# The third norm's factor moved behind the projection of the windowed attention

**Profile.** How to read it: one execution, slowest core, us unless ns; L and a number is a source line. 1 busy time by engine, 2 the same in 40 slices (tenths; PEclk the granted TensorE clock), 3 DMA queues, 4 the chain that set the end, 5 groups by cost and what they waited for, 6 DMA issues and landing times.

```text
span 117.2 us, 2108 instructions; the slowest of 8 cores (115.9 to 117.2 us)
## 1 busy us (share of the span) xinstructions
PE 103.4 (88%) x746; PEld 84.9 (72%) x746; DVE 84.6 (72%) x239; ACT 59.2 (50%) x131; POOL 33.4 (28%) x71
## 2 busy tenths in 40 slices
PE   6997998698989898989989969989876999899991
PEld 4766877676667567979979847859766798678870
DVE  5733658796877978899999996357997951474761
ACT  5051017947626432499978884715078175113800
POOL 7500677000000000089996772006303600000000
PEclk9999999999999999999999999999999999999998
DMA  3999999800000000000000000000000000000001
GB/s 76 115 276 268 335 307 318 305 19 0 0 6 0 0 0 0 0 3 0 8 0 0 0 0 0 6 0 3 0 0 0 0 6 0 0 0 6 0 0 45
DMA packets 1420, 6.16 MB, mean 53 GB/s; under 512 B 305, under 2 KB 770, under 8 KB 1154
## 3 DMA queue, kind: packets, MB, share of 16 engines
q1 hardware_dynamic: 1266, 5.90, 17.9%
q10 hardware_dynamic: 144, 0.13, 0.4%
HBM read 5.90 MB, written 0.13 MB: 51 GB/s over the span
## 4 chain that ended last, share of the span: by engine, by line
PE 48%; DVE 35%; ACT 8%; issue 6%; POOL 1%; DVEq 0%; ACTq 0%
PE bank L615 8%; DVE z_s L1061 6%; PE bank L354 4%; PE bank L450 3%; DVE negmax L943 3%; PE bank L477 3%; PE bank L673 3%; DVE Kp L938 3%; PE bank L608 2%; DVE stats L971 2%; PE bank L715 2%; PE bank L560 2%; DVE Qs L935 1%; PE bank L442 1%; ACT ET L783 1%
## 5 line engine op out<-in xcount | busy, mean ns | idle before, releaser
L354 PE MATMUL bank<-drive_in 128*128 128x256 bf16 x192 | 26.5, 282 | 1.1 <-DVE drive_in L876 1.1
L330 POOL TENSOR_TENSOR h_s<-ET 128x256 f32<-128x256 f32 x25 | 17.6, 729 | 33.4 <-ACT ET L837 33.4
L837 ACT ACTIVATE ET<-z_s,l2w 128x512 f32<-128x512 f32 x32 | 20.3, 710 | 3.6 <-DVE z_s L1061 3.6
L354 PEld LDWEIGHTS bank<-drive_in 128*128 128x128 bf16 x192 | 19.0, 101 | 4.1 <-DVE drive_in L876 1.1
L615 PE MATMUL bank<-h_s,W 128*128 128x256 f32 x64 | 17.6, 386 | 1.8 <-DVE h_s L1049 1.4
L1061 DVE TENSOR_TENSOR z_s<-bank,PB 128x1024 f32<-128x1024 f32 (+1 forms) x17 | 18.6, 1150 | 0.0
L615 PEld LDWEIGHTS bank<-h_s,W 128*128 128x128 f32 x64 | 10.5, 189 | 3.6 <-DVE h_s L1049 2.5
L608 PE MATMUL bank<-XN_C,W_hi 128*128 128x256 f32 x32 | 12.6, 394 | 0.0
L943 DVE TENSOR_REDUCE negmax<-bank 128x2 f32<-128x512 f32 (+1 forms) x16 | 8.5, 585 | 1.9 <-PE bank L419 1.2
L610 PE MATMUL bank<-XN_lo,W_hi 128*128 128x256 f32 x32 | 8.9, 283 | 0.0
L608 PE MATMUL bank<-XN_C,W_lo 128*128 128x256 f32 x32 | 8.9, 278 | 0.0
(11 more groups left out here) (252 smaller groups left out, 200.3 us busy)
## 6 DMA issues: line engine op xcount, KB each, us to landing
W<-in_W SPq DMA_DIRECT2D x2, 2048.0 KB, 15.2
exw<-in_exw SPq DMA_DIRECT2D x1, 836.0 KB, 19.2
l3w<-in_l3w SPq DMA_DIRECT2D x1, 304.0 KB, 5.0
l1w<-in_l1w SPq DMA_DIRECT2D x1, 256.5 KB, 4.8
xs<-in_x ACTq DMA_DIRECT2D x1, 128.0 KB, 2.5
out<-out_s SPq DMA_DIRECT2D x1, 128.0 KB, 1.7
wd<-in_wd SPq DMA_DIRECT2D x1, 64.5 KB, 2.7
Sdown<-in_Sdown SPq DMA_DIRECT2D x1, 32.0 KB, 20.6
```

What stands on the lines that cost most here:

```text
L330: nc.gpsimd.tensor_tensor(h_s[:, f % H_RING, :], g_s[:, f % G_RING, 0, :], g_s[:, f % G_RING, 1, :], ALU.add).then_inc(s_hp, 1)
L354: nc.tensor.matmul(bank[b][:, 0:N], drive_in[:, 0:P], drive_in[:, :], start=True, stop=True)
L837: nc.scalar.activation(g_s[:, f % G_RING, :, :], z_s[:, f // 2 % Z_RING, f % 2, :, :], ACT.Gelu, bias=b1[:, f:f + 1]).then_inc(s_g, 1)
```

**Starting point.**

- time, median of 3 runs: 118.99 us (118.65 to 119.20)
- the profiled execution's own time: 118.97 us
- its span on the slowest core: 117.2 us (other cores from 115.9)
- PE / VectorE / ScalarE / GpSimd busy: 88% / 72% / 50% / 28% of the span
- chain that ended last: PE 48%, VectorE 35%, ScalarE 8%, issue 6%
- granted TensorE clock, mean over the cores: 0.996 to 1.0

**Computes.**

```python
def _ln_t(v, eps=1e-05):
    m = jnp.mean(v, axis=-1, keepdims=True)
    s = jnp.var(v, axis=-1, keepdims=True)
    return (v - m) / jnp.sqrt(s + eps)
...
    def _rms_norm(x, w):
        norm = jax.lax.rsqrt(jnp.mean(x * x, axis=-1, keepdims=True) + EPS)   # EPS = 1e-06
        return x * norm * w
...
    q = (h @ W_q).reshape(Bx, Tx, H, C)
    k = (h @ W_k).reshape(Bx, Tx, H, C)
    v = (h @ W_v).reshape(Bx, Tx, H, C)
    q = _rms_norm(q, q_norm_w)
    k = _rms_norm(k, k_norm_w)
...
t = t + _L2_ffn_ref(_ln_t(t), ...)
t = t + _L3_attn_ref(_ln_t(t), ...)
```

**Modification.** TensorE makes centred channels directly: it multiplies `centring` = I - 1/128 with y_s, and adds the turned residual rows R[1], which have their mean taken off already. The two 128-token halves go separately, the first copied out by VectorE and the second by ScalarE, and go into the projection without the norm's factor. The mean and variance of the rows are still taken, from a second product. The factor 1/sqrt(var + 1e-5) is worked out in the same steps as the 32 factors of the heads (34 columns then) and multiplies the values as they are copied to `vall`; for queries and keys it cancels in the head norm, but for the small constant, which is scaled with the variance (`rms_eps`). The drives `ln2` go from 20 to 2, `ln2_turned` goes (3), and the load of ScalarE's table for Exp moves behind the squares.

```diff
@@ DRIVE
-    ... "ln2": 20, "ln2_turned": 3,
+    ... "ln2": 2,
@@ GpSimd, at the start
+                link(nc.gpsimd.tensor_scalar(centring[:, :], ident[:, :], 1.0 / P, None, ALU.subtract))
@@ TensorE, project
                     for t in range(NT):
+                        if L == 3:
+                            pe.wait_ge((s_xn[2], s_xc[2])[t], 1)
                         nc.tensor.matmul(bank[QK_BANKS[t]][:, 0:2 * P], xn_c[:, T(t)], W[:, 0:2 * P], start=(L == 3), stop=True).then_inc(s_qk[L], 1)
+                        if L == 3 and t == 0:
+                            residual_rows(1)
@@ TensorE, between the experts and the projection
-                for t in range(NT):
-                    nc.tensor.matmul(bank[(2, 6)[t]][:, 0:P], ident[:, :], XN_T[1][:, t, :], start=True, stop=False)
-                pe.wait_ge(s_ys, 1)
-                for t in range(NT):
-                    nc.tensor.matmul(bank[(2, 6)[t]][:, 0:P], y_s[:, T(t)], ident[:, :], start=False, stop=True).then_inc(s_y2, 1)
-
-
-                turn_xn(2, bank[7], 0)
+                pe.wait_ge(s_zero, 4 + len(shift))
+                for t in range(NT):
+                    nc.tensor.matmul(bank[XC_BANKS[t]][:, 0:P], R[1][:, t, :], ident[:, :], start=True, stop=False)
+                    nc.tensor.matmul(bank[R2_BANKS[t]][:, 0:P], ident[:, :], XN_T[1][:, t, :], start=True, stop=False)
+
+                def centred(t):
+                    pe.wait_ge(s_ys, t + 1)
+                    nc.tensor.matmul(bank[XC_BANKS[t]][:, 0:P], centring[:, :], y_s[:, T(t)], start=False, stop=True).then_inc(s_xT[2], 1)
+
+                def residual_rows(t):
+                    nc.tensor.matmul(bank[R2_BANKS[t]][:, 0:P], y_s[:, T(t)], ident[:, :], start=False, stop=True).then_inc(s_y2, 1)
+
+                centred(0)
+                residual_rows(0)
+                centred(1)
+                drive("ln2", 2)
                 pe.wait_ge(s_l3w, 16)
-                pe.wait_ge(s_R[2], 1)
                 project(3, XN_C[2], Wqkv3)
@@ ScalarE, attention (after its copies of the turned queries and keys)
+                    if L == 3:
+                        for t in range(NT):
+                            nc.scalar.activation(vall[:, t, :, 0:HD], bank[V3_BANK][:, T(t)].rearrange("p (h d) -> p h d", d=HD), ACT.Copy,
+                                                 scale=rstd[:, NT * 2 * HEADS + t:NT * 2 * HEADS + t + 1]).then_inc(s_v[L], 1)
@@ ScalarE
-                nc.scalar.activation(y_s[:, :], bank[7][:, 0:N], ACT.Identity, bias=b2two[:, :]).then_inc(s_ys, 1)
-                load_table(ACT.Exp)
-                keep_residual(2, (2, 6))
-
-                keep_xn(2, 7)
+                for t in range(NT):
+                    nc.scalar.activation(y_s[:, T(t)], bank[7][:, T(t)], ACT.Identity, bias=b2two[:, :]).then_inc(s_ys, 1)
+                act.wait_ge(s_xT[2], 2)
+                nc.scalar.copy(XN_C[2][:, T(1)], bank[XC_BANKS[1]][:, 0:P]).then_inc(s_xc[2], 1)
                 for t in range(NT):
                     act.wait_ge(s_qk[3], t + 1)
                     nc.scalar.activation(sq[:, t, :], bank[QK_BANKS[t]][:, 0:2 * P], ACT.Square).then_inc(s_sq, 1)
                     nc.scalar.copy(xq[:, t, :], bank[QK_BANKS[t]][:, 0:2 * P]).then_inc(s_raw, 1)
-                keep_v(3)
+                keep_residual(2, R2_BANKS)
+                load_table(ACT.Exp)
+                act.wait_ge(s_vp[3], 1)
@@ VectorE
-                layer_norm(2, [bank[b][:, 0:P] for b in (2, 6)], lambda t: dve.wait_ge(s_y2, t + 1))
+                dve.wait_ge(s_xT[2], 1)
+                nc.vector.tensor_copy(XN_C[2][:, T(0)], bank[XC_BANKS[0]][:, 0:P]).then_inc(s_xn[2], 1)
+                moments(2, [bank[b][:, 0:P] for b in R2_BANKS], lambda t: dve.wait_ge(s_y2, t + 1), slice(NT * 2 * HEADS, NT * 2 * HEADS + NT))
+                link(nc.vector.tensor_scalar(rms_eps[:, :], mvs[2][:, :, 1], 1e-5, -0.5 * 1e-6, ALU.add, ALU.mult))
...
-                link(nc.vector.tensor_scalar(vneg[:, 0:NT * heads], vneg[:, 0:NT * heads], -0.5 / HD, -0.5 * 1e-6, ALU.mult, ALU.add),
+                sums = vneg[:, 0:NT * heads].rearrange("p (t g) -> p t g", t=NT)
+                link(nc.vector.scalar_tensor_tensor(sums, sums, -0.5 / HD, rms_eps[:, :, None].broadcast_to([P, NT, heads]), ALU.mult, ALU.add),
                      lambda: cosines(1))
-                for k, step in enumerate(rsqrt_steps(NT * heads)):
+                for k, step in enumerate(rsqrt_steps(NT * heads + NT)):
                     link(step(), rotated if k == 3 else None)
```

More of the change, by code:

```diff
@@ L42 @@
 MAX_GROUPS = ((0, 1, 2), (3, 4, 5), (6, 7))
-QK_BANKS, V_BANK = (1, 2), 6
+QK_BANKS, V_BANK, V3_BANK = (1, 2), 6, 7
+XC_BANKS, R2_BANKS = (0, 3), (5, 4)
 S_RING, T_RING = 3, 3
@@ L90, in build @@
         identb = sb("identb", [P, P], BF16)
+        centring = sb("centring", [P, P])
         band, bandb, bandTb = sb("band", [P, 2, KEYS]), sb("bandb", [P, 2, KEYS], BF16), sb("bandTb", [P, 2, KEYS], BF16)
@@ L153, in build @@
         R0_centred = diag0
+        rms_eps = sb("rms_eps", [P, NT])
         stats, mvs = sb("stats", [P, NT, 6]), [sb(f"mv{k}", [P, NT, 2]) for k in range(4)]
-        vneg, rstd, ntmp, nfac1, nfac2 = (sb(n, [P, NT * 2 * HEADS]) for n in ("vneg", "rstd", "ntmp", "nfac1", "nfac2"))
+        vneg, rstd, ntmp, nfac1, nfac2 = (sb(n, [P, NT * 2 * HEADS + NT]) for n in ("vneg", "rstd", "ntmp", "nfac1", "nfac2"))
         E2, rowsum2, rinv2 = sb("E2", [P, NT, N]), sb("rowsum2", [P, NT]), sb("rinv2", [P, NT])
@@ L178, in build @@
         sa_s, sc_s = sb("sa_s", [EH, N]), sb("sc_s", [EH, N])
-        out_s = sb("out_s", [P, N])
+        out_s = XN_T[2][:, :, :].rearrange("p t c -> p (t c)")
         s_x, s_wb, s_wd, s_bqkv, s_l1w, s_l2w, s_W1, s_W2, s_l3w, s_exw, s_out = (sem("in_" + n) for n in (
@@ L280, in _ @@
                 nc.gpsimd.memset(l2_bias[:, :], -L2_SHIFT).then_inc(s_zero, 1)
+                pool.wait_ge(s_ident, 1)
+                link(nc.gpsimd.tensor_scalar(centring[:, :], ident[:, :], 1.0 / P, None, ALU.subtract))
                 nc.gpsimd.memset(qk_T[:, :, :, :, 3, :], 0.0).then_inc(s_zero, 1)
@@ L399, in project @@
                 def project(L, xn_c, W):
+                    V = V_BANK if L == 1 else V3_BANK
                     for t in range(NT):
+                        if L == 3:
+                            pe.wait_ge((s_xn[2], s_xc[2])[t], 1)
                         nc.tensor.matmul(bank[QK_BANKS[t]][:, 0:2 * P], xn_c[:, T(t)], W[:, 0:2 * P], start=(L == 3), stop=True).then_inc(s_qk[L], 1)
+                        if L == 3 and t == 0:
+                            residual_rows(1)
                     for t in range(NT):
-                        ins = nc.tensor.matmul(bank[V_BANK][:, T(t)], xn_c[:, T(t)], W[:, 2 * P:3 * P], start=(L == 3 and t == 0), stop=(t == NT - 1))
+                        ins = nc.tensor.matmul(bank[V][:, T(t)], xn_c[:, T(t)], W[:, 2 * P:3 * P], start=(L == 3 and t == 0), stop=(t == NT - 1))
                     ins.then_inc(s_vp[L], 1)
@@ L486, in turn_outputs @@
                         ins.then_inc(s_oB[L], 1)
-                    drive(f"l{L}_prep", 7)
+                    free = 7 if L == 1 else 0
+                    drive(f"l{L}_prep", free)
+                    if L == 3:
+                        pe.wait_ge(s_R[2], 1)
                     for t in range(NT):
-                        if t == 1:
+                        if L == 1 and t == 1:
                             pe.wait_ge(s_v[L], 1)
@@ L502, in attention @@
                             ins.then_inc(s_qkT[L], 1)
-                    drive(f"l{L}_after_qkt", 7)
+                    drive(f"l{L}_after_qkt", free)
                     if L == 3:
@@ L516, in attention @@
                     scores(3)
+                    pe.wait_ge(s_v[L], 1 if L == 1 else NT)
                     drive(f"l{L}_after_s3", 7)
@@ L965, in attention, with moments @@
                                                 ALU.mult).then_inc(s_on[L], 1)
-                def moments(k, tiles, ready):
+                def moments(k, tiles, ready, cols=slice(0, NT)):
                     for t in range(NT):
@@ L975, in moments @@
                     link(ins)
-                    link(nc.vector.tensor_scalar(vneg[:, 0:NT], mvs[k][:, :, 1], 1e-5, -0.5, ALU.add, ALU.mult))
+                    link(nc.vector.tensor_scalar(vneg[:, cols], mvs[k][:, :, 1], 1e-5, -0.5, ALU.add, ALU.mult))
                 def layer_norm(k, tiles, ready):
```

**Outcome.** The kernel now needs 1.5% less time.

The kernel with the change takes 117.15 us (117.06 to 117.19, 4 runs) against 119.09 us (118.65 to 119.20) on the same chips: a ratio of 0.9849, 95% interval 0.9827 to 0.9870. It is faster by 1.9 us between the medians, by 1.8 us by the ratio. The forecast was a gain of 3.0 us (116.0, range 115.2 to 117.1).

The account below looks back on a forecast made before the run. No engine is full; one chain of dependent steps bounds the kernel. Its stretch from y_s to the sums falls from 6.10 to 3.1 us, 3.0 us earlier, the rest shifted: 116.0 us predicted, range 115.2 to 117.1.

Parts of the forecast that it names:

- The main cause of the gain: From y_s to the first sum of squares by head: root, normalising and transpose leave the chain, sums start 3.0 us earlier.
- 3.1 us: New stretch from y_s to the sums of squares, steps plus hops, instead of 6.10 us; sums near 76.9, not 79.95.
- y_s of half a tile, to the centring product: First step of the new stretch: 0.3 us, an estimate from 0.48 for the whole y_s.
- copy of tile 0, to the projection: Copy of half a tile ahead of the projection: 0.3 us, an estimate.
- vneg and rms_eps: Two small steps behind bn_aggr, ahead of the sums: 0.18 us each.
- hops: Eight hops between the steps of the new stretch, 0.02 to 0.03 us each, 0.2 in all.
- the moments, and not the square of the projected rows: Ahead of the sums: square of tile 0 ends near 76.1, so VectorE's moments end last, not ScalarE.
- the same chain, shifted: Everything from the sums on stays the same chain, only earlier; columns and a broadcast operand add under 0.1 us.
- The two more columns: In the steps from the sums on: with a broadcast operand they add under 0.1 us.
- have 2 us of slack: ScalarE: two scaled value copies, some 0.5 us, precede the rounding of the last experts' weights, which has 2 us slack.
- second load: A second table load ahead of the square would cost 1.3 us and leave 117.3 us.
- The rival by which it falls: With 20 drives fewer, TensorE's clock halves behind the projection; 90 to 98 us nearly doubles, kernel about 123.8; slower 0.03.

**Why the prediction missed the size.**

**The main cause of the gain held.** The forecast said that the gain comes from one serial stretch: in the kernel before, the projection waits for moments, a root of eight small instructions, normalising, transpose and copy, and after the change it waits only for a product with the centring matrix and a copy, while the moments run beside the projection and the root shares the steps of the head norms. Measured from the bias step at the end of the experts' stage (y_s) to the first sum of squares by head, the stretch fell from 6.10 to 3.85 us on all cores, and the kernel from 119.09 to 117.15 us. A kernel with the change, in which TensorE makes the second half of the residual rows ahead of the projection, took 116.62 us; with only the moments and a root of two columns put ahead of the projection again it took 119.32 us. That shows the cause: those waits are worth 2.7 us there, more than the whole measured gain.

**The first step that failed: "3.1 us" for the new stretch.** The forecast added up the steps from y_s to the sums with nothing in between but short hops. It took 3.85 us, terms in order, each from start to start:

| term | forecast | measured |
|---|---|---|
| y_s of half a tile, to the centring product | 0.30 | 0.63 |
| centring product, to the copy | 0.5 | 0.42 |
| copy of tile 0, to the projection | 0.3 | 0.47 |
| projection and second residual product, to bn_stats | 0.9 | 0.90 |
| bn_stats and bn_aggr | 0.52 | 0.62 |
| vneg and rms_eps | 0.36 | 0.81 |
| hops | 0.2 | inside the others |

Two things were missed, of about 0.4 us each. TensorE runs its list in order: the four products that lay down the residual start behind the last product of the experts and end 0.26 us after the first half of y_s is there, and the second centring product and two drives hold the projection until 0.18 us after the copy's end. This share is read from the starts and ends in the trace; no run takes it away by itself. And the moments now fall into the time in which GpSimd multiplies with the sines: with those products left out, vneg and rms_eps, the two small steps on the variance behind the moments, took 0.17 us each instead of 0.37 and 0.38, the stretch 3.44 us instead of 3.85, and the kernel 116.47 us. With the second residual product put ahead of the projection, in place of the two drives, the moments ended before GpSimd began, and the stretch took 2.74 us. What the forecast had right here is that the moments, and not the square of the projected rows (done at 76.56 us), end last before the sums at 77.83 us.

**The second step that failed: "the same chain, shifted" behind the sums.** It was shifted at two places by another amount. Up to the scaled queries and keys 0.3 us were won beyond the sums, and the forecast had no reason for it: in the kernel before, the first two steps of the root took 0.43 and 0.66 us beside GpSimd, after the change 0.17 and 0.20, which is 0.7 us from start to start. Of this, 0.16 us went ahead of the root, where VectorE's product with the cosines and the scaling of the sums meet GpSimd's products at other moments than before (0.71 and 0.49 us, before 0.63 and 0.40). Another 0.25 us went behind these two steps, nearly all of it because VectorE begins its sum of the rotation 0.24 us later in the root; the trace names nothing that it waits for, and the cause stays open. The two more columns cost 0.01 us a step, as little as forecast. Then 0.5 us were lost. VectorE's first shift, two small steps on the maxima of the scores, ends with GpSimd's second subtraction on the last experts' weights, in both kernels: at 92.30 us, 2.53 behind the start of that work at 89.77, and at 90.42 us, 2.52 behind 87.90. That start hangs on ScalarE, which rounds these weights first. From the scaling of the queries and keys to GpSimd's start it took 5.37 us before and 5.92 after, as the change puts the two scaled copies of the values ahead of the rounding.

**The third, which is the same error seen from ScalarE: the copies "have 2 us of slack".** ScalarE itself has such an idle time, 2.36 us before its next copy in the kernel before. But what it feeds is GpSimd, and GpSimd holds up VectorE on the chain. With the copies put behind the rounding, and TensorE's wait for the values moved back to the place that needs them, the kernel took 116.50 us instead of 117.15.

The sum goes up: 3.0 forecast, less 0.75 in the stretch to the sums, plus 0.3 in the root, less 0.5 at the shift, is 2.05; the stretch to the end of the shift is shorter by 2.01 and the kernel by 1.94. With the residual product ahead of the projection and the rounding ahead of the copies, the kernel took 115.99 us, 2.9 under the kernel before: over a third of that had been lost to the order of two engines' lists. That this is nearly the forecast 3.0 us is in part chance: this kernel won 3.35 us up to the sums, more than forecast, and lost 0.33 of them again by xq, where the first step of the root takes 0.70 us beside GpSimd.

**What held of the rest.** The load of ScalarE's table of 1.28 us did go into a wait, and no second load came ahead of the squares. The clock stayed at 1.00. The rival by which it falls was a real one, as the kernel before with 2 drives instead of 20 and none of 3 shows: means of 0.73 and 0.65 from 74 to 79 and from 79 to 85 us, 119.62 us instead of 118.93. But the forecast had its reason and its price wrong. It trusted in the 40 drives behind the projection, and that run had them too and lost the clock; what differs is the stretch of the change, where TensorE was busy for 5.00 of 5.00 us, against 2.17 in that run. And the fall cost 0.7 us, not the 7.8 us that the forecast put down for the window of 90 to 98 us: in that run this window was back at a clock of 1.00. The Trainium skill, page "TensorE: Matmul & The Clock Gate", section "HAM oscillation — how this bites in real kernels", describes another kernel, where a wait for DMA behind each burst of products makes the clock fall again, and advises a loop order in which TensorE stays warm. The trace of that run agrees in kind, with one wait for VectorE: TensorE stood idle for 2.37 us, and the clock fell within them.

**What to carry to other kernels.**

Slack is not read from an engine's own idle time: follow what it feeds, through GpSimd too, to the next step on the chain. Where a change moves VectorE's small linked steps, lay GpSimd's timeline beside them, before and after, for 0.17 us can become 0.4 to 1.2 us and the chain of waits names no culprit. When a serial piece is taken out, look at what the in-order lists now put first (preparing products, drives, the second half of a pair); reordering a few entries in the lists of TensorE and ScalarE was worth 1.2 us here, against 1.9 for the whole change.

**What the runs showed of the hardware.**

VectorE's small steps beside GpSimd don't take a bit longer: they end 0.02 to 0.05 us behind the end of GpSimd's instruction. Durations and ends in us:

| kernel | VectorE step | it ends | GpSimd's instruction ends |
|---|---|---|---|
| before | first root step, 0.43 | 82.37 | 82.33 |
| before | second root step, 0.66 | 83.06 | 83.01 |
| after | vneg, 0.37 | 77.39 | 77.36 |
| after | rms_eps, 0.38 | 77.80 | 77.77 |
| after | subtraction to shift_T, 1.18 | 90.42 | 90.40 |
| rounding first | subtraction to shift_T, 1.12 | 89.68 | 89.66 |
| residual product first | first root step, 0.70 | 79.37 | 79.33 |

Reductions such as the sums of squares took 0.42 us with GpSimd busy and idle. It goes the other way too: in the kernel before, a product with the sines that began at 81.61 us, with VectorE's product with the cosines under way from 81.60 to 82.01, took 0.72 us instead of the 0.45 of the one ahead of it, and the first root step then ended with it. The Trainium skill, page "SBUF — State Buffer", section "Who interferes with whom", states that the two engines share one pair of ports under an exclusive lock, held for a whole instruction: VectorE's copies, casts, tensor_scalar and operations with two inputs in SBUF can come under it, and tensor_reduce does not on trn2; the engine that begins first holds the ports. All seven rows, the product with the sines and the reductions agree with that. One thing fits less well: a cast of 0.17 us that began 0.07 to 0.08 us before the end of GpSimd's instruction passed without a wait, in the kernel before and in the one with the rounding first.
